# A two-layer graph network: one register load per VectorE step, and edge positions compared slot by slot

## The edit

A second table holds, for each step, the values that the step's places need: for the chunk of lag 1 its reach and two first columns, for lag 4 its reach, for lag 6 its reach and two first columns (first layer), and for lags 3 and 5 the same of the second layer. It is filled once, before the loops. A step then loads seven values (first layer) or four (second) at its top. The relative positions `relC` are kept in f32 rather than bf16, and in the first layer the comparison of eight slots in one operation of 256 elements becomes eight operations of 32 elements, each with the slot's position as a per-partition scalar.

```diff
-        relC = sb("relC", [P, T], bf16)
+        relC = sb("relC", [P, T])
+        by_step = sb("by_step", [1, (NCH + 6) * STEP], i32)
...
+        def step_meta(eng, m, u, lo, hi):
+            _, got = nc.values_load_multi_w_load_instructions(
+                by_step[0:1, ds((m * UNROLL + u) * STEP + lo, hi - lo)], engines=[eng.engine], min_val=0, max_val=N,
...
+            chain(dve.memset(by_step[:, :], 0))
+            for lag, lo, width in ((1, 0, 3), (4, 3, 1), (6, 4, 3), (3, 7, 1), (5, 8, 3)):
+                dve.tensor_copy(steps[:, lag:lag + NCH, lo:lo + width], metas[:, :, 0:width])
...
-            def add_windows(L, m, u, lag, rows_):
+            def add_windows(L, m, u, lag, rows_, reach, first):
...
                 dve.wait_ge(L["sum_done"], k + 1)
                 dve.wait_ge(L["fac_ready"], k + 1)
                 apart(dve)
-                reach, *first = chunk_meta(dve, k, 3)
...
             def step0(m, u):
-                add_windows(L, m, u, 6, D + 1)
+                apart(dve)
+                near, near_0, near_1, mid, far, far_0, far_1 = step_meta(dve, m, u, 0, 7)
+                add_windows(L, m, u, 6, D + 1, far, (far_0, far_1))
...
-                    reach, *first = chunk_meta(dve, k, 3)
+                    first = (near_0, near_1)
-                    with dve.If(reach < NW):
-                        dve.tensor_tensor(ohn[s4], iota[:, 0:NW].unsqueeze(1).to_broadcast([P, SPC, NW]),
-                                          table(relC, k).unsqueeze(2).to_broadcast([P, SPC, NW]), ALU.is_equal).then_inc(s_sdst_edge, 1)
+                    with dve.If(near < NW):
+                        for s in range(SPC):
+                            one = dve.tensor_scalar(ohn[s4][:, s, :], iota[:, 0:NW], relC[:, ds(k * SPC + s, 1)], None, ALU.is_equal)
+                        one.then_inc(s_sdst_edge, 1)
...
-                    reach, = chunk_meta(dve, k, 1)
-                    with dve.If(reach < NW):
+                    with dve.If(mid < NW):
...
             def step1(m, u):
-                add_windows(L, m, u, 5, P)
+                apart(dve)
+                mid, far, far_0, far_1 = step_meta(dve, m, u, 7, 11)
+                add_windows(L, m, u, 5, P, far, (far_0, far_1))
...
-                    reach, = chunk_meta(dve, k, 1)
-                    with dve.If(reach < NW):
+                    with dve.If(mid < NW):
```

More of the change, by code:

```diff
@@ L26 @@
 META = 12
+STEP = 12
 UNROLL = 8
@@ L364, in chunk_meta @@
                 meta[0:1, ds(k * META, count)], engines=[eng.engine], min_val=0, max_val=N,
+                skip_runtime_bounds_check_because="dst values, N for padding, or a difference of two")
+            return got
+        def step_meta(eng, m, u, lo, hi):
+            _, got = nc.values_load_multi_w_load_instructions(
+                by_step[0:1, ds((m * UNROLL + u) * STEP + lo, hi - lo)], engines=[eng.engine], min_val=0, max_val=N,
                 skip_runtime_bounds_check_because="dst values, N for padding, or a difference of two")
@@ L1109, in _ @@
             chain(dve.tensor_tensor(metas[:, :, 0], reach2[:, 0, :], reach2[:, 1, :], ALU.max))
+            steps = by_step[:, :].rearrange("p (s n) -> p s n", n=STEP)
+            chain(dve.memset(by_step[:, :], 0))
+            for lag, lo, width in ((1, 0, 3), (4, 3, 1), (6, 4, 3), (3, 7, 1), (5, 8, 3)):
+                dve.tensor_copy(steps[:, lag:lag + NCH, lo:lo + width], metas[:, :, 0:width])
             plain, moved = (reach2[:, h, 0:NG] for h in range(2))
```

## What the kernel has to compute

```python
# layer 0: one score per edge
h_trans = features @ W_att_w.T + W_att_b
e = leaky_relu((s_src[src] + s_dst[dst] + bias) * scaling, 0.2)
exp_e = jnp.exp(e - segment_max(e, dst)[dst])
alpha = exp_e / (segment_sum(exp_e, dst)[dst] + 1e-09)
h_neigh = segment_sum((features @ W1_w.T + W1_b)[src] * alpha[:, None], dst)
...
# layer 1: 64 scores per edge
eh = edge_h @ W_fcr.T
alpha = segment_softmax(eh, dst, N)
agg = segment_sum(alpha * (h[src] + eh), dst)
```

## Baseline

| what | value |
| --- | --- |
| time, median of 3 runs | 4136.73 us (4136.26 to 4138.12) |
| time of the profiled execution | 4137.84 us |
| span of the profiled execution | 4135.8 us |
| GpSimd busy | 3025.7 us (73%) |
| TensorE busy | 2899.9 us (70%) |
| VectorE busy | 2433.5 us (59%) |
| ScalarE busy | 646.0 us (16%) |
| chain that ended last | GpSimd 65%, issue 23%, VectorE 5%, TensorE 4%, DMA 2% |

### Its profile

One profiled execution on the slowest core, in us unless ns is written; L12 is line 12 of the kernel. 1 busy time (PEld: TensorE's weight loads), 2 busy tenths in 40 slices (PEclk: granted clock), 3 DMA queues, 4 the chain that ended last, 5 costly groups with the idle time before them and its releaser, 6 DMA issues.

```text
span 4135.8 us, 89302 instructions
## 1 busy us (share of the span) xinstructions
PE 2899.9 (70%) x15386; PEld 2621.2 (63%) x15387; DVE 2433.5 (59%) x5319; ACT 646.0 (16%) x1629; POOL 3025.7 (73%) x3205
## 2 busy tenths in 40 slices
PE   3766666666666666666778777777777778787874
PEld 3766666666666666666756666666666667666663
DVE  6665565555555555555665555555555555555556
ACT  1111110111101111000231111111111112111112
POOL 6777777777777777777357777777777777777774
PEclk7555555555555555555576677777677676767665
DMA  5222222222222222222033333333333333333331
GB/s 145 45 45 43 45 42 42 45 42 42 42 45 42 43 45 42 42 43 43 18 77 67 68 71 69 66 67 74 66 67 74 66 66 71 69 67 68 72 64 25
DMA packets 383895, 235.24 MB, mean 57 GB/s; under 512 B 299623, under 2 KB 306068, under 8 KB 382837
## 3 DMA queue, kind: packets, MB, share of 16 engines
q0 software_dynamic: 100864, 104.99, 14.9%
q10 hardware_dynamic: 250822, 108.40, 10.8%
q1 hardware_dynamic: 31406, 15.06, 1.5%
HBM read 222.87 MB, written 5.30 MB: 55 GB/s over the span
## 4 chain that ended last, share of the span: by engine, by line
POOL 65%; issue 23%; DVE 5%; PE 4%; DMA 2%; DVEq 1%; ACT 1%; SPq 0%; ACTq 0%
POOL zring L508 64%; PE ps L866 1%; DMA zring<-xtab,srcT 1%; PE ps L886 1%; DVEq L363 1%; PE ps L895 1%; DVE ps L1147 1%; DVE arena L1149 1%; DVE arena L1439 0%; PE ps L841 0%; PE ps L911 0%; ACT arena L673 0%; DMA wl<-in_L_gnn_W_att_b_dram 0%; DVE ps L1225 0%; DMA negd<-arena 0%
## 5 line engine op out<-in xcount | busy, mean ns | idle before, releaser
L508 POOL DMA_INDIRECT zring<-htab,srcT x1576 | 1493.8, 948 | 501.0 <-issue 480.3
L508 POOL DMA_INDIRECT zring<-xtab,srcT x1512 | 1435.1, 949 | 461.2 <-issue 454.2
L886 PE MATMUL ps<-ident,arena 128*128 128x128 f32 x1616 | 419.1, 441 | 469.8 <-ACT arena L673 469.8
L866 PE MATMUL ps<-arena,big 128*128 128x32 f32 x3232 | 556.0, 337 | 170.1 <-DVE acc L1196 89.2
L886 PEld LDWEIGHTS ps<-ident,arena 128*128 128x128 f32 x1616 | 359.8, 328 | 496.6 <-ACT arena L673 427.1
L866 PEld LDWEIGHTS ps<-arena,big 128*128 128x128 f32 x3232 | 537.3, 260 | 205.0 <-issue 204.5
L1147 DVE TENSOR_TENSOR_SCAN ps<-neg,arena,ps 128x512 f32<-128x512 bf16 x402 | 518.0, 1289 | 58.9 <-issue 30.5
L866 PE MATMUL ps<-arena,zring 128*65 128x32 f32 x3232 | 395.6, 297 | 197.2 <-DVE acc L1196 103.3
L866 PEld LDWEIGHTS ps<-arena,zring 128*65 128x65 f32 x3232 | 370.6, 229 | 212.6 <-issue 212.6
L1149 DVE TENSOR_TENSOR_SCAN arena<-neg,ps 128x512 f32<-128x512 bf16 x404 | 493.2, 1221 | 13.8
L1004 PE MATMUL ps<-WRd,big 128*128 128x128 f32 x1616 | 312.7, 353 | 261.3 <-DVE big L1421 261.0
(11 more groups left out here) (181 smaller groups left out, 2630.1 us busy)
## 6 DMA issues: line engine op xcount, KB each, us to landing
neg<-negd ACTq DMA_DIRECT2D x404, 128.0 KB
landed<-xtab SPq DMA_DIRECT2D x3072, 0.3 KB
landed<-htab SPq DMA_DIRECT2D x3072, 0.2 KB
big<-in_edge_attr_dram ACTq DMA_DIRECT2D x101, 256.0 KB
arena<-in_edge_attr_dram ACTq DMA_DIRECT2D x100, 256.0 KB
zring<-htab,srcT POOLq DMA_INDIRECT x1576
landed_act<-xtab ACTq DMA_DIRECT2D x1536, 0.3 KB
landed_act<-htab ACTq DMA_DIRECT2D x1536, 0.2 KB
```

The lines of the kernel that those rows point to most:

```text
L508: g.indirect_dma_start(zz[k % NZ][0:rows_, s, 0:w], None, tab[:, :], bass.IndirectOffsetOnAxis(ap=srcT[0:rows_, k * SPC + s:k * SPC + s + ...
L866: last = pe.matmul(bank(5 + s % 2, 0, NW)[0:rows_, :], lhs[b][:, s, 0:rows_], oh[s2][:, s, 0:NW], start=s < 2, stop=s >= SPC - 2)
L886: last = pe.matmul(bank(s2, i * P, (i + 1) * P), eb[:, i * P:(i + 1) * P], ident[:, :], start=True, stop=True)
```

## Forecast, written ahead of the run

The prediction took GpSimd's gathers to bound the kernel, with VectorE's changed step inside its slack and the table's filling hidden; only 2 to 5 us at the layers' ends would return, giving 4133 us, range 4122 to 4158 us.

## Measured

Change in run time: +0.45%.

The changed kernel takes 4156.41 us in the median of seven runs (4151.5 to 4161.32), against 4136.73 us: 1.0045 times as long, 95% interval 1.0036 to 1.0054. It is slower; the forecast was 4133 us and "within 0.2%". The profiled execution took 4161.32 us, its span is 4159.4 us, 23.6 us more than before.

The account below looks back on a forecast made before the run.

Parts of the forecast that it names:

- What bounds the kernel: Both layers, GpSimd: gathers at 0.95 us of work plus 0.30 us to the next issue, 3865 us of the span.
- 1576 x 1.25: First of the two gather products on GpSimd: gathers times us per gather, given as 1975 us.
- The step that failed: VectorE's first-layer step: 0.5 us shorter to 0.3 us longer, inside the slack, so gathers and loops keep their time.
- a slack of 0.37 us per step: VectorE's wait for gathered rows in the first layer: 53.8 us over 144 steps.
- The comparison: First-layer step on VectorE: one compare of 438 ns becomes eight of 32 elements, about 0.44 to 1.9 us.
- The loads: First-layer step: one load of seven values replaces three; returns over 1.2 us if cost goes by call, nothing if by value.
- The named way to the other side: First layer: compares cost 1.3 us more than loads return, 0.5 us or more past slack in each of 200 steps, about 4240 us.
- The ends: VectorE's last steps after each layer's gathers: about 1 us returns in a few steps per layer, 2 to 5 us in all.

## Looking back

### Why the prediction was wrong

**What bounds the kernel was right.** GpSimd's gathers follow each other at 0.95 us of work and 0.30 us to the next issue in both kernels, and the change leaves that as it was. (A slip without effect: 1576 x 1.25 is 1970, not 1975; the rows themselves add up to 1974 us.) The second layer kept its slack too: VectorE still waits 440.5 us for rows there, 502.9 us before.

**The step that failed** is the sum of VectorE's first-layer step: I took it as 0.5 us shorter to 0.3 us longer, inside a slack of 0.37 us per step, "so the gathers keep their pace and the loops keep their time". It became 107.7 / 202 = 0.53 us longer. Three terms make that up, and the third was not in the forecast.

- The comparison: 268.0 - 88.5 = 179.5 us over 202 steps, 0.89 us per step. Eight operations of 32 elements take 1.33 us where one of 256 took 0.44 us: each shows 246 ns, and they overlap in part. The forecast bounded the eight by 0.44 and 1.9 us, which held them, but the step was summed as if the low end were likely. With the eight comparisons alone put into the kernel before, it took 4259.87 us, 1.0296 times as long.
- The loads: three of 0.75, 0.75 and 0.31 us became one of 1.03 us, 0.77 us per step less, of which 0.67 us (134.4 us in all) came back as less idle time. The forecast's "over 1.2 us" for a load was read from the idle time ahead of two operations, and that holds more than the load: ahead of the update, 18 pauses at the start of a round make up 90.8 of the 211.9 us in the stretch that it read. The measured cost goes neither by the call alone nor by the value alone. With the loads by table and the one comparison kept, the kernel took 4132.87 us, 0.9987 times the time before.
- The pause where VectorE's loop of eight steps starts over: not in the forecast at all. It rose from 5.05 to 7.90 us on average, 62.6 us over 22 restarts, 0.31 us per step. Without it the first two terms come to 0.22 us per step, and the slack holds them.

**The main cause of the outcome** is therefore that VectorE's first-layer step, lengthened by the eight comparisons until little slack was left, was pushed past the pace of the gathers by a longer pause at the loop's start. The waits for gathered rows fell from 65.7 us to nothing, and VectorE ended the layer's loop late: the first dense operation starts at 2048.40 us and not at 2027.51 us, 20.9 us of the 23.6 us by which the profiled span grew. It takes both parts. With eight semaphore increments ahead of the loop and not one operation in it changed, the pause was 5.5 us and the kernel took 4127.69 us, 0.9971 times the time before; with one operation of 0.2 us per step left out (the bias add), which also brought the pause to 5.1 to 5.7 us, it took 4125.18 us. With one comparison instead of eight, VectorE waited 226.9 us for rows; the longer pauses would have taken some 70 us of that, by an estimate from their lengths. The change as written took 0.9971 or 1.0045 times the time before, by where its loop happens to lie.

**The range held by luck.** 4156.41 us lies inside 4122 to 4158 us, but by a rise that the forecast gave 0.19, against 0.68 for within 0.2%.

**The named way to the other side was right in kind, and not enough by itself.** It had the comparisons cost 1.3 us per step more than the loads return, and the kernel at 4240 us. Measured, they cost 0.22 us per step more, inside the slack of 0.36 us (72.2 / 202); the pause, which it does not name, made that 0.53 us, 0.17 us past the slack.

**The ends.** The filling of the table took 3.9 us (58.27 to 62.17 us) and moved the first step of the loop by some 2 us (68.48 us for its first comparison, 66.31 us before), and no gather waited for it, as forecast. Of the gain of 2 to 5 us forecast from loads ahead of waits at the layers' ends, the runs show 1.4 us: GpSimd's wait after the last gather of the first layer was 29.4 us with the loads by table and one comparison, 30.8 us before; after the second layer it was 21.9 us in both. In the changed kernel it is hidden behind the late VectorE.

The pause agrees in kind with a section of the Trainium skill, "Runtime: NRT & Kernel Launch", on instruction fetch mechanics: a taken branch whose target is not in the window held on chip forces a fetch, and the engine stalls. The trace agrees only so far as the most instruction-queue packets go with the longest pauses: 846 and 847 packets with 7.5 to 8.4 us, 824 with 5.1 to 5.7 us, 777 to 801 with 4.1 to 5.4 us. That a fetch is what fills the pause was not shown. What decides how long it is was not settled either; shifting the loop by 128 increments left it at 7.6 to 8.4 us.

### What to carry to other kernels

Where an engine follows another with little slack, write down that slack per step first (here 0.36 us), and sum every term of the step against it, the restart of the loop among them: the time between the last operation of a round and the first of the next is in the timeline. Here one operation of 256 elements took 0.44 us, and eight of 32 elements 1.33 us for the same 256; gathering three register loads into one did pay, and raised VectorE's waits for rows in the first layer from 65.7 to 226.9 us where the comparison was left whole. Before a change of a few tenths of a per cent is judged, shift the loop by some harmless instructions and time it again: a loss like this one can come from where the code lies.

### What the runs showed that was not expected

- Eight semaphore increments that run once took the time from 1.0045 to 0.9971 of the kernel before, a larger step than the change itself made.
- The first layer's gathers are a little shorter in every kernel with the eight comparisons: a mean of 949 ns before, 946 ns with the loads alone, 943 to 945 ns with the comparisons; 5 ns over 1512 gathers are 7.6 us. With the eight increments the first layer's gathers took 1426.9 us in all, 1435.1 us before: 8.2 of the 12.75 us by which that kernel is faster than the one before. So most of that gain is not from the loads. Why the gathers are shorter was not tried.
- The granted TensorE clock in the first layer, 100 to 1900 us, was 0.50 (1.2 GHz) in the profiled execution before and 1.00 (2.4 GHz) in that of the changed kernel, while TensorE did the same work in both. The 128x128 products that turn the scores took 441 ns in each, and the runs of the changed kernel at a mean clock of 0.60 to 0.61 took 4154.32 and 4156.83 us, in the midst of those at 0.85. The clock shows no part in the result.
